# Triangle attention and global attention on one core: another order of product units, normalisation on ScalarE, and two weight matrices multiplied ahead

**Profile.** How to read it: one execution, slowest core, us unless ns; L and a number is a source line. 1 busy time by engine, 2 the same in 40 slices (tenths; PEclk the granted TensorE clock), 3 DMA queues, 4 the chain that set the end, 5 groups by cost and what they waited for, 6 DMA issues and landing times. The chain is left out here.

```text
span 5634.2 us, 212039 instructions
## 1 busy us (share of the span) xinstructions
PE 4920.7 (87%) x87968; PEld 4186.9 (74%) x87968; DVE 3681.9 (65%) x6141; ACT 2477.8 (44%) x6232; POOL 2234.4 (40%) x1165
## 2 busy tenths in 40 slices
PE   7888888888877999999789999979888879888867
PEld 6677776677764799999569999967777767777756
DVE  3677763777764566666546666644777754777767
ACT  5555545555532333333233333326555536555533
POOL 0677760777755000000320000000777741777730
PEclk9999999999988999999899999989999989999988
DMA  2000002000002000000110000011000011000012
GB/s 78 20 19 20 20 17 67 18 20 19 20 24 90 19 14 14 14 14 14 61 44 14 14 14 17 14 38 54 18 20 20 19 37 46 20 20 20 19 44 86
DMA packets 183274, 162.65 MB, mean 29 GB/s; under 512 B 23216, under 2 KB 178480, under 8 KB 183088
## 3 DMA queue, kind: packets, MB, share of 16 engines
q1 hardware_dynamic: 183088, 160.07, 9.4%
HBM read 109.66 MB, written 50.33 MB: 28 GB/s over the span
## 5 line engine op out<-in xcount | busy, mean ns | idle before, releaser
L810 POOL TENSOR_TENSOR tri_work<-tri_v,tri_work 128x1024 f32<-128x1024 f32 x768 | 1807.0, 2367 | 595.7 <-PE tri_psum L566 595.2
L724 DVE TENSOR_TENSOR tri_work<-tri_v,tri_psum 128x1024 f32<-128x1024 f32 x1280 | 1505.4, 1217 | 251.4 <-PE tri_psum L566 236.4
L566 PE MATMUL tri_psum<-tri_work 128*32 128x64 f32 x65536 | 1211.2, 230 | 273.9 <-DVE tri_work L724 252.9
L566 PEld LDWEIGHTS tri_psum<-tri_work 128*32 128x32 f32 x65536 | 1048.2, 117 | 490.0 <-DVE tri_work L724 402.1
L1216 ACT ACTIVATE global_work<-global_psum 128x512 f32<-128x512 f32 x512 | 306.2, 598 | 1059.1 <-PE global_psum L1164 1059.1
L1300 POOL TENSOR_TENSOR global_work<-global_work,global_bp 128x256 f32<-128x256 f32 x64 | 46.1, 738 | 1677.5 <-DVE global_work L1282 1670.4
L1257 DVE TENSOR_REDUCE global_work<-global_work 128x1 f32<-128x512 f32 x512 | 349.3, 682 | 503.7 <-ACT global_work L1216 503.7
L1184 PE MATMUL global_psum<-global_v_high,global_pT_high 128*128 128x256 f32 x2048 | 616.7, 301 | 2.7 <-DVE global_pT_low L1275 2.7
L1184 PE MATMUL global_psum<-global_v_low,global_pT_high 128*128 128x256 f32 x2048 | 577.5, 282 | 0.0
L1184 PE MATMUL global_psum<-global_v_high,global_pT_low 128*128 128x256 f32 x2048 | 577.5, 282 | 0.0
L1164 PE MATMUL global_psum<-global_k_high,global_q_high 128*128 128x512 f32 x1024 | 422.8, 413 | 23.0 <-DVE global_q_low L1238 21.6
(11 more groups left out here) (136 smaller groups left out, 7913.1 us busy)
## 6 DMA issues: line engine op xcount, KB each, us to landing
tri_work<-in_x SPq DMA_DIRECT2D x192, 128.0 KB, 2.1
tri_work<-x SPq DMA_DIRECT2D x192, 128.0 KB, 2.1
x<-tri_work SPq DMA_DIRECT2D x128, 128.0 KB, 1.7
tri_work<-in_x SPq DMA_DIRECT2D x128, 64.0 KB, 2.2
global_work<-x SPq DMA_DIRECT2D x16, 512.0 KB, 4.2
xn<-global_work SPq DMA_DIRECT2D x16, 512.0 KB, 3.3
qT<-global_work SPq DMA_DIRECT2D x32, 256.0 KB, 2.1
global_work<-qT SPq DMA_DIRECT2D x64, 128.0 KB, 2.2
```

The costliest lines, as they stand in the source:

```text
L566: mm = nc.tensor.matmul(psum[32 * g:32 * g + 32, OW, region * N:region * N + N], v1_diag[:, c * 32:c * 32 + 32], src[:, at_ * N:at_ * N + ...
L724: nc.vector.tensor_tensor(prod_d[k % 2].rearrange("p (d j) -> p d j", d=CU), v2[:, c:c + CU, :], psum[:, A[n.slot], (c // D) * N:(c // D + ...
L810: nc.gpsimd.tensor_tensor(prod_p[k % 2].rearrange("p (d j) -> p d j", d=CU), v2[:, c:c + CU, :], a_sb[n.slot][:, h * N:(h + 1) * N].unsque ...
```

**Old kernel.**

| what | value |
|---|---|
| median of 3 runs | 5632.52 us (5631.88 to 5634.49) |
| the profiled execution: its time, its span | 5635.91 us, 5634.2 us |
| PE busy, weight loads busy | 87%, 74% of the span |
| DVE, ACT, POOL busy | 65%, 44%, 40% |
| granted TensorE clock, mean | 0.949 |

**Computes.**

```python
# triangle layer (0 and 2); H = 8 heads, d_k = 32, E = 256
q, k, v1, v2 = (x @ W).reshape(B, N, N, H, d_k)            # for Wq, Wk, Wv1, Wv2
att = softmax(einsum('bilhd,bljhd->biljh', q, k) / sqrt(d_k), axis=2)
out = einsum('biljh,bilhd,bljhd->bijhd', att, v1, v2)       # product over l
h = layer_norm(x + out.reshape(B, N, N, E) @ Wo)            # "first normalisation"
h = relu(h @ W1 + b1) @ W2 + b2 + h
x = layer_norm(h)                                           # "second normalisation"
# global layer (1): 4096 tokens per image, one head of 256 channels
xn = layer_norm(x)
q, k, v = xn @ w_q + b_q, xn @ w_k + b_k, xn @ w_v + b_v
x = xn + softmax(q k^T / 16) v @ w_p + b_p
```

**Modification.**

**The triangle layers.** (1) `UNITS` goes from `DDPDDPDPDDPDDPDP` to `DDDPDPDPDPDDPDPD`: still ten and six, but the first three units of a step are VectorE's, GpSimd's units lie at 3, 5, 7, 9, 12, 14 instead of 2, 5, 7, 10, 13, 15, and VectorE's is the last. (2) On TensorE the Wo matrix comes behind two units instead of three, and the later dense steps move among the units; the transposes of the attention weights now have two units and more between them and the transposes of the pair. (3) Both normalised tiles are made by ScalarE, as `x * rstd + shift` with `shift = -mean * rstd`; VectorE makes `shift` in place of the two tiles. The instruction that added eps to the variance is gone: eps is the bias of the square root and a constant in one of the five small instructions. Mean and variance are kept in PSUM. (4) On ScalarE the square root moves ahead of the copies of the pair and of the attention weights, and the two new tiles stand between these. (5) On VectorE six units instead of five come before the attention weights, and two instead of three behind the reciprocal root.

**The global layer.** W_v W_p is formed once ahead of the loop, and b_v W_p is added to b_p. The v of the loop is then already multiplied by w_p and has no bias: line 993 becomes a copy, and per tile the transposes (1195), the matrix w_p (1201), the copy between (1221) and one VectorE instruction go. The remaining one is `y = sum * inv + (xn + b_p)`.

The core of the diff:

```diff
-            UNITS = "DDPDDPDPDDPDDPDP"
+            UNITS = "DDDPDPDPDPDDPDPD"
...
-            scratch = psum[:, X, E:E + 4].rearrange("p (a b) -> p a b", a=2)
-            variance, tmp = scratch[:, 0], scratch[:, 1]
+            moments = psum[:, X, E:E + 4]
+            mean_of, var_of = (moments.rearrange("p (a b) -> p b a", b=2)[:, k] for k in range(2))
+            tmp1, tmp2 = (psum[:, X, E + 4 + 2 * k:E + 6 + 2 * k] for k in range(2))
...
+                        if dense or last:
+                            if dense:
+                                act.wait_ge(s["mean1"], after(prv))
+                            if last:
+                                act.wait_ge(s["mean2"], after(old))
+                            nc.scalar.activation(root, var_of, ACT.Sqrt, bias=eps).then_inc(s["root"], 1)
...
+                        if dense:
+                            act.wait_ge(s["rstd"], after_root(n, 5))
+                            act.wait_ge(s["hT_mm"], after(prv - 1))
+                            nc.scalar.activation(hn, h0, ACT.Identity, bias=shift[:, 0:1], scale=rstd[:, 0:1]
+                                                 ).then_inc(s["hn_ready"], 1)
...
-                        if dense or last:
-                            act.wait_ge(s["variance"], after_root(n, 1, 1))
-                            nc.scalar.activation(root, variance, ACT.Sqrt).then_inc(s["root"], 1)
+                        if last:
+                            act.wait_ge(s["rstd"], after_root(n, 5))
+                            act.wait_ge(s["out_stored"], after(old - 1, 16))
+                            nc.scalar.activation(on, psum[:, X, 0:E], ACT.Identity, bias=shift[:, 1:2], scale=rstd[:, 1:2]
+                                                 ).then_inc(s["on_ready"], 1)
...
+                            dve.wait_ge(s["root"], after_root(n, 1, 1))
+                            nc.vector.reciprocal(near, root).then_inc(s["rstd"], 1)
+                            dve.wait_ge(s["rstd"], after_root(n, 1))
+                            nc.vector.scalar_tensor_tensor(tmp1, var_of, EPS_TRI, near, ALU.add, ALU.mult).then_inc(s["rstd"], 1)
+                            dve.wait_ge(s["rstd"], after_root(n, 2))
+                            nc.vector.scalar_tensor_tensor(tmp2, tmp1, -0.5, near, ALU.mult, ALU.mult).then_inc(s["rstd"], 1)
...
+                            nc.vector.scalar_tensor_tensor(rstd, tmp2, 1.5, near, ALU.add, ALU.mult).then_inc(s["rstd"], 1)
+                            dve.wait_ge(s["rstd"], after_root(n, 4))
+                            nc.vector.scalar_tensor_tensor(shift, mean_of, -1.0, rstd, ALU.mult, ALU.mult).then_inc(s["rstd"], 1)
...
-                            nc.vector.tensor_scalar(hn, h0, mv1[:, 0:1], rstd[:, 0:1], ALU.subtract, ALU.mult
-                                                    ).then_inc(s["hn_ready"], 1)
...
-                            nc.vector.tensor_scalar(on, psum[:, X, 0:E], mv2[:, 0:1], rstd[:, 1:2], ALU.subtract, ALU.mult
-                                                    ).then_inc(s["on_ready"], 1)
...
+            @block.tensor
+            def _(pe):
+                pe.wait_ge(weights_in, 16 * WEIGHTS)
+                for k in range(KC):
+                    for m in range(KC):
+                        mm = nc.tensor.transpose(psum[:, 0, (m * KC + k) * P:(m * KC + k + 1) * P], wv[:, k, m * P:m * P + P], eye)
+                mm.then_inc(wvT_mm, 1)
+                pe.wait_ge(wvT_copy, 1)
+                for k in range(KC):
+                    for m in range(KC):
+                        nc.tensor.matmul(psum[:, 1, k * E:(k + 1) * E], wvT[:, m, k * P:k * P + P], wp[:, m, :],
+                                         start=(m == 0), stop=(m == KC - 1))
...
-                            nc.vector.tensor_tensor(v_sum, psum[:, 6:8, :].rearrange("p a (t c) -> p (a t) c", c=E),
-                                                    bv[:, :].unsqueeze(1).to_broadcast([P, T4, E]), ALU.add
-                                                    ).then_inc(s["v_sum"], 1)
+                            nc.vector.tensor_copy(v_sum, psum[:, 6:8, :].rearrange("p a (t c) -> p (a t) c", c=E)
+                                                  ).then_inc(s["v_sum"], 1)
...
-                            if dense and op == "T1":
...
-                                    mm = nc.tensor.transpose(psum[:, X, k * P:k * P + P], o_sb[:, k * P:k * P + P], eye)
...
-                            if dense and op == "T4":
...
-                                    mm = nc.tensor.matmul(psum[:, Y, 0:E], oT[:, k * P:k * P + P], wp[:, k, :],
-                                                          start=(k == 0), stop=(k == KC - 1))
...
-                            nc.vector.tensor_scalar(o_sb, psum[:, O[prv.slot], 0:E], inv[prv.slot], None, ALU.mult
-                                                    ).then_inc(s["o_ready"], 1)
+                            dve.wait_ge(s["res_ready"], after(prv))
+                            dve.wait_ge(y_stored[(prv - 2).slot], slot_after(prv - 2))
+                            nc.vector.scalar_tensor_tensor(y[prv.slot], psum[:, O[prv.slot], 0:E], inv[prv.slot], xn_bp[prv.slot],
+                                                           ALU.mult, ALU.add).then_inc(s["y_ready"], 1)
```

126 lines of the change are left out of this document (57 added, 69 removed).

**Effect.** The edit saved 9.2% of the run time.

The changed kernel takes 5115.43 us (median of 4 runs, 5109.28 to 5117.03), the kernel before 5632.71 beside it: ratio 0.9079, 95% interval 0.9064 to 0.9095. The forecast was 5125. The profiled execution took 5109.28, its span is 5107.6.

A forecast was written before the change was run, and what follows sets the result against it. TensorE bounds the global layer; in the pair stage no engine does, each waits for another. From 5635.9 us, 450 (pair stage) and 65 (global layer) go and 8 come back: 5129, or 5125 for the median; range 5070 to 5330.

The forecast's parts named there:

- The start: Start of a pair-stage step: Wo at 1.02 us, second MLP matrix at 4.88, second statistics at 7.36 without the 0.74 wait.
- The root: Middle of a pair-stage step: square root done at about 9.8 us, ahead of 10.51, so the 0.84 wait goes.
- The rings: Pair stage: three chains of waits between engines, within 0.2 us of one another, so the step was taken as 16.7.
- the ring: Pair-stage chain through GpSimd: four products end at 13.53 us, units 14 and 15 follow, giving a step of 16.61.
- ring through VectorE's last product: Pair-stage chain: VectorE's products end at 13.86 us, then last unit and first MLP matrix, giving a step of 16.46.
- ScalarE's tiles: Pair stage: each normalised tile takes 0.55 us on ScalarE, between 0.47 and 0.91; the transposed tile is ready at 14.3.
- The clock: Pair stage: granted clock taken at 1.00; if it still falls in every second step, 55 us comes back.
- the first rival: Pair stage: clock still falls every second step and tiles take 0.91 us; step 17.64, kernel 5242 us; chance 0.20.
- The global layer: TensorE loses the w_p matrix and two transposes per tile: 1.02 us each, 65 us in all, between 49 and 72.
- the fold: Ahead of the global layer, multiplying the weights once costs 6.7 to 9 us, taken as 8.
- The slower rival: Pair stage: VectorE's five small instructions wait for GpSimd, 5.9 us a step; step 22.6, kernel 5857 us; chance 0.04.
- the second rival: Pair stage: only VectorE's work goes, 0.91 + 0.16 us a step; step 19.26, kernel 5443 us; chance 0.10.

The follow-up runs named there:

- root_behind: The changed kernel with ScalarE's square root and first normalised tile moved behind the copies of the attention weights; 5571.94 us, ratio 0.9892.
- early_p: The changed kernel with GpSimd's first unit standing third in the order of units, not fourth; 5099.28 us, ratio 0.905.
- v1_first: early_p with the pair's transposes directly behind those that end the second MLP matrix, and the v1 matmul ahead of unit 11; 5096.28 us, ratio 0.9045.
- sbuf_filled: The changed kernel with moments and intermediate values in SBUF, and TensorE making the next pair's v1 matmul three times over; 5410.19 us, ratio 0.9602.
- tight: v1_first with unit 12 ahead of the normalised tile's transposes and the first MLP matrix ahead of the last unit; 5253.87 us, ratio 0.9324.
- tiles_dve: The changed kernel in its new order, but VectorE makes both normalised tiles instead of ScalarE; 5187.06 us, ratio 0.9207.

**Why the prediction was right, step by step.**

- **The start** was right to 0.01 us. From 313.59, Wo comes at 1.03 (forecast 1.02), the second MLP matrix at 4.88 (4.88), the second statistics at 7.36 (7.36), without a wait.
- **The root** is done at 9.77 (9.8), the reciprocal starts at 10.32 (10.51): 0.55 us to spare, where 0.7 were forecast. root_behind shows that this place decides: without it the kernel is 458 us slower, and the whole gain of the pair stage is gone.
- **The rings.** GpSimd's four products end at 13.55 (13.53), and the step is 16.62 where the ring said 16.61. VectorE's product, ready at 13.66 (13.86), came with more room than forecast. The prediction speaks of three rings and adds up two; the one that it left out is next: early_p and v1_first are held at 16.48 and 16.47 by the chain through the normalised tile, ScalarE and TensorE's transposes. The prediction's ring through VectorE's last product comes to 16.46 as well, but it is not the chain that is seen to wait. There is some luck in 16.7 too: it added 0.09 to 16.61 for small delays, while the steps are 16.62 and the mean of 16.68 comes from longer steps at the ends of the stages.
- **ScalarE's tiles** took 0.56 to 0.57 (0.55); the transposed tile is ready at 13.68 (14.3), the first MLP matrix starts at 14.63 (14.48). The Trainium skill ("ScalarE: Activation LUTs", Rules for kernel authors) gives VectorE up to about three times ScalarE's speed for additions and multiplications, in bf16; for this fp32 tile out of PSUM the rows show no such factor (VectorE's 0.54 is in the earlier trace rows).
- **The clock** was at 1.00 from the first h0 to the last of each pair stage, as taken; the first rival's dip in every second step did not come.
- **The global layer** gave 1.08 a tile (1.02, in which two loads of 0.14 stand as 0.26 and make 0.28), the fold cost 8.1 us (8).
- **The slower rival** was rightly put aside, and for the right reason: with the moments in SBUF its mechanism is there, at 464 us, of which sbuf_filled gives 167 to the clock: 2.65 us of blocking a step where 5.9 were forecast.

What was wrong is the price of the second rival. 19.26 took the 0.91 of the tiles as a loss that can be removed alone. In the old order the step stays at 20.1 to 20.3 in the means of the stages when ScalarE makes the tiles, since TensorE waits for the tile all the same and then runs 128 matmuls in 3.3 us instead of 2. The wait for the tile, 0.78 before, was in none of the prediction's rows. The same omission of the clock made the expectation for root_behind too low: a wait of TensorE in the middle of the step was priced at its length, and it cost about half as much again.

**What to carry to other kernels.**

Where the granted clock falls behind a wait of TensorE, price the wait at its length plus what the work behind it loses at the lower clock, read from rows at both levels; a reordering that removes such a wait can be worth more than the sum of its instructions, and one that leaves it was worth next to nothing here. Before moving an operation, list for every unit what its wait semaphores name, not only for the step that is moved: tight lost its gain to a copy that the moved matrix had covered. Small VectorE instructions beside a busy GpSimd keep one operand in PSUM.

**What was not expected of the hardware.**

- Four kernels with quite different faults (the order of before, the old order with the tiles on ScalarE, the root behind the copies, the moments in SBUF) all have steps of 20.1 to 20.4 us in the means of the stages and of 20.5 in the middle of them. In the last three TensorE waits 1.2 to 2.5 us in front of the normalised tile's transposes, and the granted clock behind it falls to 0.50 once in every step. That this shared length hides what the single waits are worth is argued from it, not shown.
- Not every wait lowers it: waits of 0.51 and 0.19 a step (tiles_dve) and one of 1.03 (tight) left the granted clock at 1.00. What tells these from the others was not settled.
- VectorE instructions of two columns, blocked one after the other, took 0.72 and 2.27 us, each to the end of GpSimd's running product; the two behind them, with GpSimd idle, ran in 0.16.
